# Seven experts whole and the last one by tiles: a retention and mixture-of-experts kernel on eight cores

## The chip, the cores and the metric

One Trainium2 chip, all eight of its cores. Every core runs the same program on its own two of the 16 sequences, with all weights; the cores exchange nothing. The metric is device microseconds of the slowest core for one execution.

## The reference, cut to what is computed

The input x is (16, 256, 128). It is layer-normalised to xn, and two branches read xn; the output is x plus both.

```python
# branch 1: retention with 16 heads of 8
q, k, v = xn @ W_q.T, xn @ W_k.T, xn @ W_v.T          # per head, t = 256
attn = einsum('bihd,bjhd->bhij', q, k) * decay / sqrt(8)
y = einsum('bhij,bjhd->bihd', attn, v)
yn = groupnorm(y) * gn_weight + gn_bias               # mean, var per sequence and head
a = yn @ W_o.T
# branch 2: two rounds of a mixture of 8 experts, F = 256
for _ in range(2):
    zn = z * rsqrt(mean(z*z) + 1e-6) * norm_w         # z starts as xn
    combine = router(zn)                              # top 2 of 4 groups, top 1 of 2 experts in each
    h = silu(einsum('td,efd->tef', zn, w1))
    z = z + einsum('tef,edf,te->td', h, w2, combine)
out = x + a + z
```

All experts are computed for all tokens and weighted with combine, which is zero for those not chosen.

## The kernel before

A core has 512 tokens, four tiles (0 to 3) of 128, in two halves (tiles 0, 1 and tiles 2, 3). It is written by engine: each of the five blocks (SyncE, TensorE, ScalarE, VectorE, POOL) is one instruction stream in a fixed order, and semaphores join them. In each of two rounds there are 16 steps; step s makes w1's hidden chunk s of 128 rows for all 512 tokens (`expert_up`, L419; three passes L428 to L430, because the normalised input and w1 are each split into a high part zhi, w1hi and a low part zlo, w1lo). Chunks 0 and 1 are made in halves of 256 tokens (`half_up`, L432). ScalarE's `hidden` (L657) turns a chunk into hf with Silu. Two chunks make one expert. The tables `PE_AT`, `ACT_AT`, `DVE_AT` and `POOL_AT` (L67 to L100) say behind which (round, step) each further piece of work stands in its engine's stream; each engine's `others` reads them.

Expert products: `expert_down` (L461) multiplies hf of one expert with w2 for four tiles into one of two banks, down[e % 2]. VectorE's `weigh` (L787) adds a tile, times its combine weight, to z in round one and to total in round two; s_acc counts these sums, and `acc_of` gives the count at which one is done. Experts 0 to 5 run so ("whole"), behind the steps in `PE_AT["down"]`. Experts 6 and 7 run behind step 15 in `ending` (L473), in the order of ENDING: tiles 0 and 1 of expert 6, tiles 0 and 1 of expert 7, tiles 2 and 3 of expert 6, tiles 2 and 3 of expert 7, so that the first half of the tokens is done early. The product of expert 7 first waits for the last hidden chunk.

The seam of the rounds: with the first half done, ScalarE squares one tile and VectorE the other (`square_sum`), POOL raises the mean to the power -0.5 (`mean_square_root`, L1026), VectorE normalises z to zn (`normalise`, L782), TensorE transposes zn (`norm_transpose`, L387), ScalarE copies the transposed half to zhi (`norm_high`, L636), VectorE subtracts to zlo (`norm_low`, L769). Then the same for the second half. TensorE fills in with the retention's products: `ret_earlier` (L546), transposes of half 0, `ret_av(0)`, transposes of half 1, `ret_av(1)`. Round two then starts.

Round two's further work: the router's small steps on VectorE (steps 0 to 3), with three small ones on ScalarE (`router_tanh`); the group moments of the retention on POOL, their mean over heads on TensorE behind step 3 (`ret_head_mean`, L569), copied by ScalarE (`ret_mean`); POOL's `group_affine` (step 3) and then `start_total` (L1032, step 4), which makes total = z + x and waits for the end of the router; ScalarE's `ret_norm`; TensorE's `ret_out` (step 8); VectorE's `ret_add`.

The start: SyncE loads x in two halves, then w1 in four groups of four chunks (group 0 holds chunks 0 to 3), w_proj, a table, w2 and the decay; ScalarE's queue loads the head (identity, router weights). TensorE keeps busy with WARM (30) products of zeros; then come the transposes of half 0, FILL (4) more products of zeros, and the transposes of half 1. VectorE computes layer-norm statistics, POOL three powers, and VectorE normalises tiles 0 and 1 to zn, makes w1lo of chunks 0 and 1 (for which ScalarE must have made w1hi of group 0), and then normalises tiles 2 and 3. z, for the retention, is made behind the two zlo.

The output leaves in three writes: tiles 0 and 1 together and tile 2 from SyncE, tile 3 from ScalarE's queue.

## Time and profile before

| | us |
|---|---|
| runs shown (median 83.47) | 82.55, 83.47, 85.05 |
| the profiled execution | 82.44 |
| its span, slowest core (core 3) | 80.7 |
| spans of the eight cores | 79.5 to 80.7 |
| busy in the span: TensorE, VectorE, ScalarE, POOL | 75.1, 51.0, 31.2, 9.2 |

The span runs from the first to the last instruction of the slowest core; the 1.74 us between it and the execution's time lie around it. Times in the trace count from the span's start. Busy time of TensorE is modelled, since its matmuls are pipelined: how far apart they start says more than how long each lasts. An fp32 product appears as two passes.

### The profile page before, as it was taken

What the parts mean: (1) busy time and instruction counts of PE and PEld (TensorE: products, weight loads), DVE (VectorE), ACT (ScalarE), POOL (GpSimd) and SP (SyncE); (2) the same over time, 40 slices, a digit from 0 to 9 for tenths busy, and PEclk for the clock granted to TensorE, in tenths of its full rate; (3) what the DMA queues carried; (4) which work ended last, traced back from release to release, by engine and by line L of the source; (5) the groups of instructions that cost most, each with busy time, mean ns of one, the idle gap of its engine ahead of it and who ended that gap; (6) DMA issues with size and microseconds to landing.
All of it is one profiled execution on the core that took longest, in us unless ns stands there. A gap on an engine that the chain in (4) does not pass through costs nothing.

```text
span 80.7 us, 2268 instructions; the slowest of 8 cores (79.5 to 80.7 us)
## 1 busy us (share of the span) xinstructions
PE 75.1 (93%) x752; PEld 66.3 (82%) x752; DVE 51.0 (63%) x188; ACT 31.2 (39%) x65; POOL 9.2 (11%) x26
## 2 busy tenths in 40 slices
PE   1998699999999999999999999999999999999970
PEld 1997568577999798979999978976999989999960
DVE  2981695779899699479656865175546351453770
ACT  3403363968914222222222222567572232520200
POOL 4047000000000000000000330604550000000000
PEclk9999999999999999999999999999999999999999
DMA  0949999200000000000000000000000000000012
GB/s 0 211 113 280 332 311 292 100 8 0 0 0 4 8 0 0 0 12 0 0 0 0 0 8 0 0 0 8 0 0 4 0 8 0 0 0 0 0 65 65
DMA packets 2458, 3.69 MB, mean 46 GB/s; under 512 B 272, under 2 KB 1040, under 8 KB 2448
## 3 DMA queue, kind: packets, MB, share of 16 engines
q1 hardware_dynamic: 2160, 3.41, 14.3%
q10 hardware_dynamic: 288, 0.15, 0.7%
q8 instruction: 6, 0.10, 0.5%
q14 instruction: 4, 0.03, 0.1%
HBM read 3.30 MB, written 0.26 MB: 44 GB/s over the span
## 4 chain that ended last, share of the span: by engine, by line
PE 82%; DMA 7%; issue 3%; ACT 2%; DVE 2%; SPq 1%; DVEq 0%; ACTq 0%
PE down L456 15%; PE down L458 15%; PE up L428 9%; PE up L430 8%; PE up L429 7%; DMA w1nat<-w 7%; PE yy L562 3%; PE score L500 2%; PE score L542 2%; PE up L444 2%; PE yy L553 2%; PE up L456 2%; PE up L450 1%; DVE total L802 1%; PE mix L413 1%
## 5 line engine op out<-in xcount | busy, mean ns | idle before, releaser
L662 ACT ACTIVATE hf<-up 128x512 f32<-128x512 f32 x32 | 18.9, 597 | 30.2 <-PE up L430 27.0
L456 PE MATMUL down<-w2nat,hf 128*128 128x128 f32 x112 | 21.7, 275 | 0.0
L458 PE MATMUL down<-w2nat,hf 128*128 128x128 f32 x112 | 21.7, 275 | 0.0
L456 PEld LDWEIGHTS down<-w2nat,hf 128*128 128x128 f32 x112 | 17.9, 191 | 1.1
L458 PEld LDWEIGHTS down<-w2nat,hf 128*128 128x128 f32 x112 | 17.0, 192 | 0.0
L802 DVE SCALAR_TENSOR_TENSOR total<-down,combine_tok,total 128x128 f32<-128x128 f32 x28 | 8.1, 345 | 9.5 <-PE down L458 8.0
L428 PE MATMUL up<-zhi,w1hi 128*128 128x512 f32 x28 | 13.7, 488 | 0.2
L430 PE MATMUL up<-zlo,w1hi 128*128 128x512 f32 x28 | 11.0, 395 | 0.0
L429 PE MATMUL up<-zhi,w1lo 128*128 128x512 f32 x28 | 11.0, 393 | 0.0
L802 DVE SCALAR_TENSOR_TENSOR z_more<-down,combine_tok,z_more 128x128 f32<-128x128 f32 x28 | 8.2, 345 | 3.4 <-PE down L458 3.3
L602 PE MATMUL up<-zeros 128*128 128x256 f32 x30 | 5.4, 359 | 1.6 <-DVE zeros L990 1.6
L428 PEld LDWEIGHTS up<-zhi,w1hi 128*128 128x128 f32 x28 | 5.3, 190 | 1.9 <-issue 1.5
L602 PEld LDWEIGHTS up<-zeros 128*128 128x128 f32 x30 | 5.2, 268 | 1.6 <-issue 1.6
L430 PEld LDWEIGHTS up<-zlo,w1hi 128*128 128x128 f32 x28 | 5.3, 188 | 1.2
L429 PEld LDWEIGHTS up<-zhi,w1lo 128*128 128x128 f32 x28 | 5.3, 191 | 0.7 <-issue 0.5
L1030 POOL TENSOR_TENSOR rstd<-ms,minus_half 128x2 f32<-128x2 f32 x2 | 1.5, 749 | 38.3 <-DVE squares_dve L779 38.3
L766 DVE TENSOR_TENSOR w1lo<-w1nat,w1hi 128x512 fp32r<-128x512 f32 (+1 forms) x5 | 2.8, 582 | 2.0 <-ACT w1hi L633 2.0
L633 ACT ACTIVATE w1hi<-w1nat 128x512 fp32r<-128x512 f32 x4 | 2.5, 627 | 3.2 <-DMA w1nat<-w 3.2
L950 DVE TENSOR_TENSOR A<-score,decay_sb 128x512 f32<-128x512 f32 x4 | 2.6, 686 | 1.2 <-PE yy L542 1.2
L1085 POOL TENSOR_TENSOR scales<-ab,minus_half 128x2 f32<-128x2 f32 (+1 forms) x3 | 2.4, 811 | 3.4 <-DVE ab L752 3.1
L542 PEld LDWEIGHTS score<-qmask,kT 32*64 32x64 f32 x64 | 1.9, 130 | 0.7 <-issue 0.7
L444 PE MATMUL up<-zhi,w1hi 128*128 128x256 f32 x8 | 2.4, 305 | 0.0
(154 smaller groups left out, 113.6 us busy)
## 6 DMA issues: line engine op xcount, KB each, us to landing
w1nat<-w SPq DMA_DIRECT2D x4, 256.0 KB, 6.6
w2nat<-w SPq DMA_DIRECT2D x4, 256.0 KB, 8.4
tl<-tail SPq DMA_DIRECT2D x1, 322.0 KB, 7.9
xin<-x SPq DMA_DIRECT2D x2, 128.0 KB, 2.5
wproj<-w_proj SPq DMA_DIRECT2D x1, 256.0 KB, 6.5
decay_sb<-decay SPq DMA_DIRECT2D x1, 256.0 KB, 8.4
out<-total SPq DMA_DIRECT2D x1, 128.0 KB, 1.7
hd<-head ACTq DMA_DIRECT2D x1, 81.5 KB, 2.5
```

What stands on the lines that cost most here:

```text
L428: pe.matmul(o, w1hi[:, k, :], zhi[:], start=True, stop=False)
L429: pe.matmul(o, w1lo[:, k, :], zhi[:], start=False, stop=False)
L430: pe.matmul(o, w1hi[:, k, :], zlo[:], start=False, stop=True).then_inc(s_up, 1)
L444: pe.matmul(o, w1hi[:, k, :], zhi[:, cols], start=True, stop=False, skip_group_check=True)
L456: pe.matmul(o[:, toks], hf[:, FC * e, toks], w2nat[:, FC * e, :], start=True, stop=False, skip_group_check=True)
L458: return pe.matmul(o[:, toks], hf[:, FC * e + 1, toks], w2nat[:, FC * e + 1, :], start=False, stop=True, skip_group_check=True)
L542: mm = pe.matmul(o, kT[rows, toks], qmask[rows, side::2, toks], start=True, stop=True, tile_position=(QROWS * quarter, Q * side), skip_gro ...
L602: pe.matmul(up[0][:, 0:T], zeros[:, 0:P], zeros[:], start=True, stop=True)
L662: act.activation(hf[:, k, :], up[n % 2][:, :], ACT.Silu).then_inc(s_h, 1)
L766: dve.tensor_tensor(w1lo[:, cols, :], w1nat[:, cols, :], w1hi[:, cols, :].bitcast(F32), ALU.subtract)\
L802: dve.scalar_tensor_tensor(out=dst, in0=src, scalar=combine[:, e // PG, e % PG, t:t + 1], in1=dst, op0=ALU.mult, op1=ALU.add).then_inc(s_a ...
L950: dve.tensor_tensor(A[:, item, first:first + BURST, quarter, :], score_bank[quarter][:, 0:BURST * P].rearrange("p (c n) -> p c n", c=BURST ...
```

## The change

- WHOLE becomes 7: expert 6 runs like experts 0 to 5, and only expert 7 runs by tiles in `ending`, each tile in a bank of its own (up[0], up[1], down[1], score[0]). ENDING is gone; VectorE's sums of the end go expert 6 tiles 0 to 3, expert 7 tiles 0 and 1, square sum, tiles 2 and 3.
- The expert products stand behind steps 6, 7, 9, 11, 13, 14, 15 in round one and 3, 5, 7, 9, 11, 13, 15 in round two.
- POOL's `start_total` stands at step 2, ahead of `group_affine`, and no longer waits for the router.
- At the seam ScalarE normalises tiles 0, 1 and 3, VectorE tile 2; ScalarE's order becomes square of tile 0, normalise 0 and 1, square of tile 2, zhi of half 0, normalise 3, zhi of half 1.
- w1's chunks 0 and 1 are loaded from ScalarE's queue behind the head, with a semaphore of their own; SyncE loads chunks 2 and 3. ScalarE splits chunks 0 and 1 first, then makes both zhi, then splits chunks 2 and 3.
- VectorE normalises tiles 2 and 3 directly behind tiles 0 and 1, ahead of w1lo; the router weights' low part is made behind both zlo.
- WARM becomes 24; FILL stands behind both transposes.

```diff
-WARM = 30
+WARM = 24
-WHOLE = E - 2
+WHOLE = E - 1
-    "down": ((0, 6), (0, 7), (0, 9), (0, 11), (0, 13), (0, 14),
-             (1, 6), (1, 7), (1, 9), (1, 11), (1, 13), (1, 14)),
+    "down": ((0, 6), (0, 7), (0, 9), (0, 11), (0, 13), (0, 14), (0, 15),
+             (1, 3), (1, 5), (1, 7), (1, 9), (1, 11), (1, 13), (1, 15)),
 POOL_AT = {
-    "total": (1, 4),
+    "total": (1, 2),
...
-        ending_bank = {(LAST - 1, 0): down[0], (LAST - 1, 1): score[0],
-                       (LAST, 0): up[0], (LAST, 1): up[1], (LAST, 2): down[1], (LAST, 3): down[0]}
+        ending_bank = (up[0], up[1], down[1], score[0])
...
# SyncE
-            load_weights(w1nat, w1, 0, s_w1)
+            sp.dma_start(w1nat[:, TB:WG, :], w1[0].rearrange("p (k n) -> p k n", k=WG)[:, TB:WG, :])\
+                .then_inc(s_w1[0], 16)
# TensorE, norm_transpose
-                    pe.wait_ge(s_zn, r * TI + n * TB + m + 1)
+                    if r == 0:
+                        pe.wait_ge(s_zn, n * TB + m + 1)
+                    elif (n, m) == (1, 0):
+                        pe.wait_ge(s_zn, TI + 1)
+                    else:
+                        pe.wait_ge(s_zn_act, TB * n + m + 1 - n)
# TensorE, expert_up
                 if r == 0 and k == TB:
+                    pe.wait_ge(s_w1hi[0], 2)
                     pe.wait_ge(s_w1lo[0], 2)
# TensorE
+            def ending(r):
+                pe.wait_ge(s_h, (r + 1) * K)
+                for t in range(TI):
+                    if t == TB:
+                        pe.wait_ge(s_acc, acc_of(r, WHOLE - 2, TI - 1))
                     if t == TI - 1:
+                        pe.wait_ge(s_A, QUARTERS * (BC * C // BURST - 1) + 1)
+                    down_tile(ending_bank[t], LAST, t).then_inc(s_down, 1)
...
             norm_transpose(0, 0)
+            norm_transpose(0, 1)
             for _ in range(FILL):
                 pe.matmul(up[0][:, 0:T], zeros[:, 0:P], zeros[:], start=True, stop=True)
-            norm_transpose(0, 1)
# ScalarE
+            def normalise(n, tiles):
+                act.wait_ge(s_rstd, n + 1)
+                for t in tiles:
+                    act.activation(zn[:, t, :], z[:, t, :], ACT.Copy, scale=rstd[:, t:t + 1]).then_inc(s_zn_act, 1)
...
             act.dma_start(hd[:], head).then_inc(s_head, 16)
+            act.dma_start(w1nat[:, 0:TB, :], w1[0].rearrange("p (k n) -> p k n", k=WG)[:, 0:TB, :])\
+                .then_inc(s_w1_first, 16)
...
-            weights_high(0)
+            weights_high(0, slice(0, TB))
             for n, cols, _ in halves():
                 norm_high(0, n, cols)
+            weights_high(0, slice(TB, WG))
             weights_high(1)
...
                     square_sum(0)
+                    normalise(0, range(TB))
                     square_sum(1)
-                    for n, cols, _ in halves():
-                        norm_high(1, n, cols)
+                    norm_high(1, 0, slice(0, T))
+                    normalise(1, range(TI - 1, TI))
+                    norm_high(1, 1, slice(T, ITEM))
# VectorE
+            def normalise():
+                dve.wait_ge(s_rstd, BC)
+                dve.tensor_scalar(zn[:, TB, :], z[:, TB, :], rstd[:, TB:TB + 1], None, ALU.mult).then_inc(s_zn, 1)
...
             layernorm_apply(zn, 0, 1, range(TB), s_zn)
+            layernorm_apply(zn, 0, 2, range(TB, TI), s_zn)
             weights_low(0, slice(0, TB))
-            layernorm_apply(zn, 0, 2, range(TB, TI), s_zn)
+            for n, cols, _ in halves():
+                norm_low(0, n, cols)
             dve.wait_ge(s_router_hi, 1)
             dve.tensor_tensor(router_w[:, NR:], head_of("router"), router_w[:, 0:NR].bitcast(F32), ALU.subtract)\
                 .then_inc(s_router_lo, 1)
-            for n, cols, _ in halves():
-                norm_low(0, n, cols)
...
-                for e, t in ENDING[:4]:
-                    weigh(r, e, t)
+                for t in range(TB):
+                    weigh(r, LAST, t)
                 if r == 0:
                     square_sum(0)
-                for e, t in ENDING[4:]:
-                    weigh(r, e, t)
+                for t in range(TB, TI):
+                    weigh(r, LAST, t)
                 if r == 0:
                     square_sum(1)
-                    for n, _, tiles in halves():
-                        normalise(n, tiles)
+                    normalise()
# POOL, start_total
-                pool.wait_ge(s_router, 2 * ROUTER_OPS)
```

## Rows read from the trace of the kernel before

**Rows 1.** The cores: span, granted clock
```profile
core 3: 80.7 us, clock 0.998
...
core 4: 79.5 us, clock 1.000
```

**Rows 2.** The page, part 4: the chain by engine
```profile
PE 82%; DMA 7%; issue 3%; ACT 2%; DVE 2%; SPq 1%; DVEq 0%; ACTq 0%
```

**Rows 3.** The chain in time: start, length, what
```profile
1.97 5.25 DMA w1nat<-w
```

**Rows 4.** Timeline of core 3 at the start: start, length, instruction [idle before]
```profile
5.90 1.70 POOL L1085 TENSOR_TENSOR scales<-ab,minus_half 128x2 f32<-128x2 f32 x2 [0.28 <-DVE ab L754]
...
7.29 0.63 ACT L633 ACTIVATE w1hi<-w1nat 128x512 fp32r<-128x512 f32 x1 [3.17 <-DMA w1nat<-w]
...
8.37 0.60 DVE L760 TENSOR_SCALAR zn<-xin,mv,scales 128x128 f32<-128x128 f32 x2
...
9.38 0.35 PE L444 MATMUL up<-zhi,w1hi 128*128 128x256 f32 x1
...
9.51 0.47 ACT L640 ACTIVATE zhi<-down,hd 128x256 fp32r<-128x256 f32 x1 [1.23 <-PE down L396]
...
10.09 0.48 DVE L771 SCALAR_TENSOR_TENSOR zlo<-down,hd,zhi 128x256 fp32r<-128x256 f32 x1 [0.65 <-ACT zhi L640]
...
10.49 1.11 DVE L760 TENSOR_SCALAR z_more<-xin,mv,scales 128x128 f32<-128x128 f32 x4
...
12.08 0.25 PE L413 MATMUL mix<-router_w,zhi 128*128 128x24 f32 x1
```

**Rows 5.** Timelines of core 4 and, last, core 7, the same stretch
```profile
10.97 0.25 PE L413 MATMUL mix<-router_w,zhi 128*128 128x24 f32 x1
...
1.64 6.49 PE L602 MATMUL up<-zeros 128*128 128x256 f32 x30 [1.64 <-DVE zeros L990]
```

**Rows 6.** Timeline of core 3, end of round one and the seam
```profile
39.06 0.38 PE L456 MATMUL down<-w2nat,hf 128*128 128x128 f32 x2
...
41.18 1.13 DVE L802 SCALAR_TENSOR_TENSOR z_more<-down,combine_tok,z_more 128x128 f32<-128x128 f32 x4 [1.36 <-PE down L458]
...
41.55 0.38 PE L456 MATMUL down<-w2nat,hf 128*128 128x128 f32 x2
...
45.76 0.31 ACT L647 ACTIVATE squares_act<-z_more 128x129 f32<-128x129 f32 x1 [1.51 <-DVE z_more L802]
...
46.61 0.80 POOL L1030 TENSOR_TENSOR rstd<-ms,minus_half 128x2 f32<-128x2 f32 x1 [1.16 <-DVE squares_dve L779]
...
46.81 0.50 PE L396 MATMUL mix<-hd,zn 128*128 128x128 f32 x2
...
48.27 0.44 PE L396 MATMUL down<-hd,zn 128*128 128x128 f32 x2
```

**Rows 7.** Timeline of core 3, early in round two
```profile
54.91 1.30 ACT L662 ACTIVATE hf<-up 128x512 f32<-128x512 f32 x2
...
55.04 0.18 DVE L859 TENSOR_SCALAR rt<-rt 128x16 f32<-128x16 f32 x1 [0.67 <-ACT rt L655]
...
55.12 0.40 PE L430 MATMUL up<-zlo,w1hi 128*128 128x512 f32 x1
...
55.66 0.47 PE L428 MATMUL up<-zhi,w1hi 128*128 128x512 f32 x1
...
58.34 1.19 POOL L1035 TENSOR_TENSOR total<-z_more,xin 128x512 f32<-128x512 f32 x1 [0.54 <-DVE combine_tok L896]
```

**Rows 8.** Timeline of core 3, the last products
```profile
74.96 0.39 PE L458 MATMUL down<-w2nat,hf 128*128 128x128 f32 x2
...
75.29 0.46 PE L456 MATMUL up<-w2nat,hf 128*128 128x128 f32 x2
```

**Rows 9.** Windows: length, busy of five engines, clock, DMA share, GB/s
```profile
2.50:3.00 0.50, 0.50 (x4) 0.50 (x4) 0.50 (x1) 0.27 (x2) 0.00 (x0) 1.00 0.93 269
...
4.00:4.50 0.50, 0.50 (x4) 0.50 (x4) 0.47 (x4) 0.13 (x1) 0.00 (x0) 1.00 0.14 4
```

More of the change, by code:

```diff
@@ L172, in wait @@
         eng.wait_ge(sem, value)
-ENDING = ((LAST - 1, 0), (LAST - 1, 1), (LAST, 0), (LAST, 1), (LAST - 1, 2), (LAST - 1, 3), (LAST, 2), (LAST, 3))
 def down_of(r, e, t=0):
-    if e < WHOLE:
-        return r * (WHOLE + 6) + e + 1
-    half, place = divmod(t, TB)
-    return r * (WHOLE + 6) + WHOLE + 3 * half + (1 if e < LAST else 2 + place)
+    return r * (WHOLE + TI) + (e + 1 if e < WHOLE else WHOLE + t + 1)
 def acc_of(r, e, t):
-    if e < WHOLE:
-        return (r * E + e) * TI + t + 1
-    return (r * E + WHOLE) * TI + ENDING.index((e, t)) + 1
+    return (r * E + e) * TI + t + 1
 def last_before(at):
@@ L291, in program @@
         s_w1 = [sem(f"s_w1_{g}") for g in range(NW)]
+        s_w1_first = sem("s_w1_first")
         s_w2 = [sem(f"s_w2_{g}") for g in range(NW)]
@@ L306, in program @@
         s_zn = sem("s_zn")
+        s_zn_act = sem("s_zn_act")
         s_znT = sem("s_znT")
@@ L471, in expert_down @@
                 mm.then_inc(s_down, 1)
-            def ending(r, half):
-                tiles = range(half * TB, (half + 1) * TB)
-                if half == 0:
-                    if r == 0:
-                        pe.wait_ge(s_w2[NW - 1], 16)
-                    pe.wait_ge(s_h, r * K + FC * LAST)
-                    pe.wait_ge(s_acc, acc_of(r, WHOLE - 2, TI - 1))
-                else:
-                    pe.wait_ge(s_A, QUARTERS * (BC * C // BURST - 1) + 1)
-                for t in tiles:
-                    mm = down_tile(ending_bank[LAST - 1, half], LAST - 1, t)
-                mm.then_inc(s_down, 1)
-                if half == 0:
-                    pe.wait_ge(s_h, (r + 1) * K)
-                else:
-                    pe.wait_ge(s_acc, acc_of(r, WHOLE - 1, TI - 1))
-                for t in tiles:
+            def ending(r):
[3 more added lines that the diff above has]
+                        pe.wait_ge(s_acc, acc_of(r, WHOLE - 2, TI - 1))
                     if t == TI - 1:
-                        pe.wait_ge(s_acc, acc_of(r, LAST - 1, TB - 1))
-                    down_tile(ending_bank[LAST, t], LAST, t).then_inc(s_down, 1)
+                        pe.wait_ge(s_A, QUARTERS * (BC * C // BURST - 1) + 1)
+                    down_tile(ending_bank[t], LAST, t).then_inc(s_down, 1)
             def ret_proj(m):
@@ L618, in _ @@
                     others(r, s)
-                ending(r, 0)
-                ending(r, 1)
+                ending(r)
                 if r == 0:
@@ L629, in _, with weights_high @@
         def _(act):
-            def weights_high(g):
-                act.wait_ge(s_w1[g], 16)
-                cols = slice(g * WG, (g + 1) * WG)
+            def weights_high(g, cols=None):
+                if cols == slice(0, TB):
+                    act.wait_ge(s_w1_first, 16)
+                else:
+                    act.wait_ge(s_w1[g], 16)
+                cols = cols or slice(g * WG, (g + 1) * WG)
                 act.activation(w1hi[:, cols, :].rearrange("p k n -> p (k n)"),
@@ L763, in weights_low @@
             def weights_low(g, cols=None):
-                dve.wait_ge(s_w1hi[g], 1)
+                dve.wait_ge(s_w1hi[g], 2 if cols == slice(TB, WG) else 1)
                 cols = cols or slice(g * WG, (g + 1) * WG)
@@ L780, in square_sum @@
                                          op0=ALU.mult, op1=ALU.mult, accum_out=ms[:, t:t + 1]).then_inc(s_sq_dve, 1)
-            def normalise(n, tiles):
-                dve.wait_ge(s_rstd, n + 1)
-                for t in tiles:
-                    dve.tensor_scalar(zn[:, t, :], z[:, t, :], rstd[:, t:t + 1], None, ALU.mult).then_inc(s_zn, 1)
+            def normalise():
+                dve.wait_ge(s_rstd, BC)
+                dve.tensor_scalar(zn[:, TB, :], z[:, TB, :], rstd[:, TB:TB + 1], None, ALU.mult).then_inc(s_zn, 1)
             def weigh(r, e, t):
```

3 lines of the change are left out of this document (1 added, 2 removed).

## The prediction, made before the change was run

> **What bounds the kernel now.** I read the spans of the cores first. They differ by 1.2 us, core 3 is the slowest and sets the time, and the granted clock is full [rows 1]. The chain of waits says what the span is made of: TensorE is 82% of it, a DMA 7%, other engines 2% each [rows 2]. So after the start the kernel is a TensorE stream with few holes, and I looked for the holes, stretch by stretch, in the timeline.
>
> The first hole is the start. The chain runs over the first load of w1, issued at 1.97 and 5.25 long [rows 3]. ScalarE waits 3.17 for it; VectorE's w1lo waits on ScalarE; and since the normalisation of tiles 2 and 3 stands behind w1lo on VectorE, it starts at 8.37 although its powers were there before 7.60. From there everything follows: zhi 9.51, zlo 10.09, z 10.49, first router product (logits) 12.08 [rows 4]. On core 4 that product starts at 10.97 [rows 5]: 1.11 earlier, and its span is 1.2 shorter [rows 1]. Span minus logits start is 68.6 on core 3 and 68.5 on core 4. What is won ahead of the logits is thus won in the time, on the slowest core.
>
> The second place is the end of round one. There VectorE's squares, POOL's power and the normalisation stand between the last expert and round two's transposes (46.81 and 48.27), and TensorE reaches both with almost no wait because retention work stands in between [rows 6]. The third is a small hole early in round two: the third pass of one up-product starts at 55.12 and the next product only at 55.66, because its hidden half starts on ScalarE at 54.91 [rows 7]. Passes of this kind follow each other at 0.23, so the hole is 0.31; a like one at the head mean makes it up to 0.45. The last is the end, where the last sums follow the last products [rows 8].
>
> **The change part by part.** Sums are made on the profiled execution: 82.44 us, of which the span is 80.7.
>
> *Start.* Tiles 2 and 3 are normalised ahead of w1lo, so they wait only for POOL's second power. POOL's second and third powers take 5.90 to 7.60 together, the third on twice the elements; I take the second as done at 6.65. The normalisation then starts at 6.75 instead of 8.37, 1.62 earlier. Before, logits stood 3.71 behind it (12.08 less 8.37). After, the same steps stand behind it, plus the router weights' subtraction, which is moved from ahead of the first zlo to behind the second. It has 12 columns; the second zlo, with 256, holds VectorE 0.40 (10.09 to 10.49), so I allow 0.1. So logits come at 10.56: a gain of 1.52. Two conditions:
> (a) w1's first tiles must be split by ScalarE before it can make zhi. The second zhi started 1.14 behind the normalisation (9.51 less 8.37), so it is due at 7.89; the first takes 0.37 ahead of it, the halved split some 0.45. The tiles must land by about 7.0. The whole 256 KB landed at 7.22 on this core [rows 3]; 128 KB issued some 0.2 earlier, behind the head's load on ScalarE's queue, should not be later. Bounds: no loss, or 0.3 if they land at 7.22 again.
> (b) The second half of x now shares the engines with w1's first tiles. That is bounded by nothing at all and by all of their 128 KB going ahead of it, 0.5 at the 269 GB/s of that stretch [rows 9]. I take 0.05, since VectorE comes to that half only after it has done with the first.
> Taken: minus 1.5, bounds minus 1.6 and minus 0.6 (0.3 of (a), 0.5 of (b) and a little).
>
> The Trainium skill, "DMA: Bandwidth & Descriptors", section "Issuing engines are not separate DMA queues", says that loads issued from different engines run on the same 16 DMA engines and interleave, so that only issue time is saved. No row of before has a load of w1 on ScalarE's queue. By that rule the first tiles land about when the whole did, 7.2 here, and the start gives 1.2 rather than 1.5.
>
> WARM goes from 30 to 24 and the four filling products move behind the second transposes. Core 7 was slowest with its 30, 6.49 from 1.64 on [rows 5]; at its pace (0.216 each) 24 end at 6.8, about when tiles 2 and 3 are normalised. Fill ends by 8.1 to 8.5 and the twelve half products (0.115 each) by 9.9, ahead of z's last tile at about 10. Cost nothing, covered by VectorE's chain.
>
> *End of round one.* Let R be the first pass of the product of expert 6 (41.55 before, its first half). Expert 6 now runs whole, so its four sums start only when all of it is there. For expert 5 this took from 39.06 to 41.18, 2.12 [rows 6]. Its four sums took 1.13, so 0.26 apart: tiles 0 and 1 of expert 7 then end at R+3.8 and the square sum at R+4.3. POOL's power (0.80) ends at R+5.2. ScalarE then normalises tiles 0 and 1. The trace has no such copy. By the rows it lies between 0.31 (its square of 128x129) and 0.47 (its 128x256 copy); I take 0.36, the second 0.26 later. Transposes start at R+5.75 and the second at R+6.0, against R+5.26 for the pair before: 0.35 late. ScalarE's square of tile 2 stands behind this normalisation in its queue, so it ends at about R+6.2; POOL's second power ends at R+7.05, the last two tiles at R+7.4. Their transposes stood at R+6.72 before (48.27), set by TensorE. Now TensorE waits for them, and what is behind moves by 0.65. Ending tile by tile without the stop for the last hidden half (0.11, below) wins nothing here, since TensorE waits anyway. Bounds: plus 0.2 (ScalarE at its quicker row, and every handoff at its shortest) and plus 1.0.
>
> *Round two.* Expert 0's product comes at step 3, 1.8 of TensorE work that needs only hidden halves 0 and 1. It goes ahead of the head mean, so ScalarE's mean, and the hidden half queued behind it, wait some 1.8 longer; TensorE has expert 0 and later expert 1 to do meanwhile. The hole of 0.31 to 0.45 goes: minus 0.4. What could be late next is the third expert product, which needs bank 0 emptied. The sum of expert 0 waits for router and total. The total (1.19 on POOL) was done at 59.53, behind the router's last step [rows 7]; now it starts once the group moments are done, near 53, so the sum starts when the router ends, about 58.8 with the shift of 0.65, and ends at 60. TensorE comes to the third product at about 60.7. Margin 0.7. The total now runs beside the router's first steps. If it held VectorE up for its whole 1.19, the router's wait of 0.67 for ScalarE [rows 7] would take half of that, and the margin the rest. Cost nothing; bounds minus 0.45 and plus 0.2.
>
> *End.* Passes of the last products follow each other at 0.11; behind the pair at 74.96 the next was due at 75.18 and came at 75.29 [rows 8]. That stop of 0.11 for the last hidden half goes, and TensorE's end and VectorE's last sums with it come 0.11 earlier. But the first 128 KB of output now leave 0.8 later, nearer to the last 64 KB. Minus 0.1, bounds minus 0.15 and plus 0.3.
>
> Sum: -1.5 + 0.65 - 0.4 - 0.1 = -1.35, so 81.1 in the frame of the profiled execution. The three runs shown are 82.55, 83.47 and 85.05, their lower two 0.1 and 1.0 above the profiled one. I add 0.3: 81.4.
>
> **The rivals.**
> A: the start gives little. The first tiles interleave with the rest of w1, and x's second half comes late: start minus 0.6, the rest as above, 82.3. For it: only 4 GB/s moved between 4.0 and 4.5 [rows 9], whatever was queued, so an earlier issue may run into the same pause. Against: condition (a) leaves until 7.0.
> B: the seam of the rounds costs its upper bound and round two gives nothing back: -1.5 + 1.0 + 0.2 = -0.3, 82.4. For it: a chain of eight handoffs now stands ahead of TensorE. Against: each has a row.
> C, slower: TensorE's clock. Six fewer warm products, and holes of up to 0.7 ahead of the second transposes. Core 7 ran its 30 at 0.216, twice the 0.11 to 0.12 of the half products, which is the low level (1.2 GHz) against 2.4, nearly throughout; if on such a core the rise to 2.4 GHz came only after the real work began, each us of that work costs one more. Half products and transposes, from 9.38 to 12.08 [rows 4], are 2.0 of work and 0.7 of waits, the eight logits products 0.9 more; 0.5 of the 2.9 would fall into VectorE's waits: +2.4, that is 83.8. If the two steps behind them are caught as well, another 2.5. It decides from 1.4 us of such work on. Against: at the low level the 24 last until 6.8 and the fill until 8.5, so there are hardly holes on just these cores; and core 3 kept its clock through its idle time before 9.4.
>
> **How the numbers follow.** Forecast 0.56, A 0.18, B 0.18, C 0.08. The likeliest is 81.4. Low end: start 1.6, seam 0.2, hole 0.45, end 0.15 give 80.4 in the profiled frame, and cores whose w1 lands later than here gain more: 80.0. High end: A and B lie at 82.6 to 82.7 with the 0.3, at 83.4 with the upper of the two runs' offsets; C is left out. A measurement of this kernel tells about 2% from no change, 1.65 us. The forecast's 1.35 lies just within, and it falls on either side: two thirds of it goes to faster, since a late w1 landing on one of eight cores costs the kernel before more than the one after. So faster 0.37, same 0.55 (the other third, A and B), slower 0.08 (C).
>
> **What would show it.** Right: normalisation of tiles 2 and 3 at about 6.7 and logits at 10.3 to 10.8 on the slowest core; ScalarE no longer held by w1; round two's second transposes about R+7.4 with TensorE idle ahead of them; no hole behind step 5 of round two; the sum of expert 0 directly behind the router. Wrong: w1's first tiles landing behind 7.3; warm passes at 0.21 behind 8.5; a stop of TensorE ahead of the third product of round two; ScalarE's normalise above 0.5 each.

## The result and the profile after

The changed kernel runs in 82.5 us (median of 20 runs, 81.91 to 90.51), the kernel before in 82.65 (20 runs). The ratio is 0.9942, 95% interval 0.9914 to 0.9969: 0.5 us faster, where 1.35 was forecast. The sign was right, the size was not. Nine of after's 20 executions, the profiled one among them, are slow, with a core whose granted clock is 0.979 or less; ratios and the column "slowest" below use the fast executions alone, which is why they show more of a gain than the two medians.

On core 1 of the profiled execution of after, w1's first tiles (chunks 0 and 1) came over 2 us later than on the other cores, so core 2, the slowest with a full clock, is the one to read. Cores of after, then the page's chain by engine, which is core 1's [rows 1, 2]:

```profile
core 1: 82.4 us, clock 0.979
core 2: 80.4 us, clock 1.000
...
core 7: 79.5 us, clock 1.000
```

```profile
PE 77%; DMA 9%; issue 3%; DVE 3%; ACT 2%; POOL 2%; DVEq 1%; ACTq 0%; POOLq 0%
```

The kernel falls into four stretches that any trace shows: from the start to the first router product (logits), to the first half product of round two, to the last row of passes of the last expert product, to the end of the span. Medians over the eight cores, worked out from each core's timeline (spans are given to 0.1, so the column "end" is good to 0.05); "slowest" is the median, over the executions, of the slowest core's span:

| kernel | start | seam | round two | end | slowest | ratio to before (95%) |
|---|---|---|---|---|---|---|
| before | 11.47 | 37.59 | 28.06 | 2.91 | 80.8 | |
| after | 10.82 | 38.39 | 27.34 | 3.35 | 80.2 | 0.994 (0.991 to 0.997) |
| one load | 10.39 | 38.39 | 27.34 | 3.49 | 80.2 | 0.996 (0.992 to 0.999) |
| both loads from SyncE | 10.59 | 38.39 | 27.34 | 3.58 | 80.2 | 0.991 (0.988 to 0.994) |
| changed, w1 waits | 10.34 | 38.40 | 27.33 | 3.39 | 80.3 | 0.999 (0.995 to 1.002) |
| one load, waits | 10.37 | 38.38 | 27.34 | 3.45 | 80.5 | 0.997 (0.994 to 1.000) |
| VectorE normalises | 10.77 | 37.88 | 27.33 | 3.30 | 79.9 | 0.993 (0.990 to 0.996) |
| sums by half | 10.70 | 37.99 | 27.34 | 3.12 | 80.2 | 0.988 (0.982 to 0.993) |
| no first write | 10.66 | 38.39 | 27.34 | 3.00 | 80.4 | 0.998 (0.994 to 1.002) |
| all repaired | 10.88 | 37.96 | 27.34 | 3.06 | 79.9 | 0.990 (0.987 to 0.994) |
| before, round two alone | 11.37 | 37.59 | 27.52 | 2.83 | 80.1 | 0.994 (0.991 to 0.997) |
| before, normalise first alone | 11.04 | 37.59 | 28.16 | 2.93 | 80.4 | 0.988 (0.984 to 0.992) |
| best parts | 10.97 | 37.58 | 27.52 | 2.87 | 79.4 | 0.979 (0.974 to 0.984) |
| best parts, ScalarE's queue | 10.64 | 37.59 | 27.51 | 2.87 | 79.2 | 0.983 (0.980 to 0.987) |
| best parts, w1 waits for x | 10.50 | 37.58 | 27.52 | 2.91 | 79.3 | 0.986 (0.981 to 0.991) |
| best parts, waits for half of x | 10.72 | 37.58 | 27.51 | 2.82 | 79.2 | 0.981 (0.977 to 0.984) |

So after against before: start -0.65, seam +0.80, round two -0.72, end +0.44. The last three vary less from core to core (the seam by under 0.1, the end by up to 0.5, round two by up to 0.4 on single cores of the kernels with before's end). The start varies by 0.3 to 3.2, in most profiles by 0.7 and more, and mostly decides which core is slowest. Each ratio compares a run with the kernel before in the same series of measurements, in which before's slowest core was at 80.7 to 81.2; so runs are compared by the ratio and not by "slowest". A ratio rests on 3 to 11 executions of the run (sums by half on 3, best parts and its variant with w1 waiting for x on 4).

**Start.** Core 2, timeline [rows 4]:

```profile
5.28 0.49 DVE L746 BATCH_NORM_STATS2 stats<-xin 128x6 f32<-128x128 f32 x2 [0.55 <-DMA xin<-x]
...
6.55 0.42 ACT L621 ACTIVATE w1hi<-w1nat 128x256 fp32r<-128x256 f32 x1 [2.52 <-DMA w1nat<-w]
...
7.31 0.60 DVE L759 TENSOR_SCALAR zn<-xin,mv,scales 128x128 f32<-128x128 f32 x2 [0.40 <-POOL scales L1081]
...
8.46 0.47 ACT L628 ACTIVATE zhi<-down,hd 128x256 fp32r<-128x256 f32 x1 [0.53 <-PE down L393]
...
9.04 0.48 DVE L770 SCALAR_TENSOR_TENSOR zlo<-down,hd,zhi 128x256 fp32r<-128x256 f32 x1 [0.40 <-ACT zhi L628]
...
11.11 0.25 PE L410 MATMUL mix<-router_w,zhi 128*128 128x24 f32 x1
```

The normalisation of tiles 2 and 3 (7.31) now waits for POOL's power and no longer for w1, as forecast. But VectorE waits 0.55 for the second half of x, whose statistics start at 5.28; on cores 0, 1 and 7 they start at 4.49. On core 1 it is the other load:

```profile
9.28 0.42 ACT L621 ACTIVATE w1hi<-w1nat 128x256 fp32r<-128x256 f32 x1 [4.81 <-DMA w1nat<-w]
...
13.56 0.26 PE L410 MATMUL mix<-router_w,zhi 128*128 128x24 f32 x1
```

**Seam.** Core 2, from expert 6's first pass (R = 40.55) to round two's first half product [rows 6]:

```profile
40.55 0.38 PE L454 MATMUL down<-w2nat,hf 128*128 128x128 f32 x2
...
42.67 1.13 DVE L800 SCALAR_TENSOR_TENSOR z_more<-down,combine_tok,z_more 128x128 f32<-128x128 f32 x4 [1.36 <-PE down L456]
...
45.66 0.69 ACT L642 ACTIVATE zn<-z_more,rstd 128x128 f32<-128x128 f32 x2 [1.11 <-POOL rstd L1027]
...
46.20 0.59 PE L393 MATMUL mix<-hd,zn 128*128 128x128 f32 x2 [0.64 <-ACT zn L642]
46.26 0.30 ACT L635 ACTIVATE squares_act<-z_more 128x129 f32<-128x129 f32 x1
...
46.85 0.70 POOL L1027 TENSOR_TENSOR rstd<-ms,minus_half 128x2 f32<-128x2 f32 x1 [1.28 <-ACT squares_act L635]
...
47.65 0.29 DVE L784 TENSOR_SCALAR zn<-z_more,rstd 128x128 f32<-128x128 f32 x1 [1.91 <-POOL rstd L1027]
...
48.09 0.42 PE L393 MATMUL down<-hd,zn 128*128 128x128 f32 x2 [0.26 <-DVE zn L784]
...
49.47 0.38 PE L442 MATMUL up<-zhi,w1hi 128*128 128x256 f32 x1
```

TensorE waits ahead of both transposes, 0.64 and 0.26, at R+5.65 and R+7.54 (forecast R+5.75 and R+7.4). ScalarE's square of tile 2 (46.26) stands behind its two normalisations, and POOL's second power behind that square.

**Round two.** Core 2 [rows 7]:

```profile
51.93 1.20 POOL L1031 TENSOR_TENSOR total<-z_more,xin 128x512 f32<-128x512 f32 x1
...
52.50 0.72 DVE L832 TENSOR_TENSOR beats<-logit 128x64 f32<-128x64 f32 x1
...
54.75 0.17 DVE L857 TENSOR_SCALAR rt<-rt 128x16 f32<-128x16 f32 x1 [0.16 <-ACT rt L649]
...
58.08 1.65 DVE L800 SCALAR_TENSOR_TENSOR total<-down,combine_tok,total 128x128 f32<-128x128 f32 x6 [0.18 <-DVE combine_tok L894]
```

The sum of expert 0 follows the router at once, as forecast.

**End.** Core 2: the issues of the three writes, and from the list of DMA issues their size and time to landing:

```profile
77.37 0.35 SPq L371 DMA_DIRECT2D out<-total  x1
...
77.82 0.38 SPq L374 DMA_DIRECT2D out<-total  x1
77.88 0.36 ACTq L736 DMA_DIRECT2D out<-total  x1
```

```profile
out<-total SPq DMA_DIRECT2D x1, 128.0 KB, 2.2
...
out<-total SPq DMA_DIRECT2D x1, 64.0 KB, 2.0
out<-total ACTq DMA_DIRECT2D x1, 64.0 KB, 2.3
```

Before, on core 3, the writes were issued at 77.03, 78.43 and 78.81 and took 1.7, 1.7 and 1.6. Now all three leave within 0.5 and the last takes 2.3.

### The profile page after: what moved, and what is told of

Its sections match the earlier page's. It is cut to its first block, busy times and chain, and to the rows that moved or that the text cites. A ratio compares the mean times of both kernels' runs of the same rounds, so it can differ in the third digit from the quotient of the medians.

```text
span 82.4 us, 2257 instructions; the slowest of 8 cores (79.3 to 82.4 us)
## 1 busy us (share of the span) xinstructions
PE 75.0 (91%) x746; PEld 67.3 (82%) x746; DVE 49.9 (61%) x185; ACT 32.3 (39%) x69; POOL 9.0 (11%) x26
## 3 DMA queue, kind: packets, MB, share of 16 engines
q1 hardware_dynamic: 2160, 3.28, 12.4%
## 4 chain that ended last, share of the span: by engine, by line
PE 77%; DMA 9%; issue 3%; DVE 3%; ACT 2%; POOL 2%; DVEq 1%; ACTq 0%; POOLq 0%
PE down L454 15%; PE down L456 15%; PE up L426 9%; DMA w1nat<-w 9%; PE up L428 8%; PE up L427 8%; PE up L442 2%; PE score L486 2%; PE score L528 2%; PE up L448 2%; POOL rstd L1027 2%; PE up L445 2%; PE yy L548 1%; PE mix L564 1%; DVE total L800 1%
## 5 line engine op out<-in xcount | busy, mean ns | idle before, releaser
L454 PE MATMUL down<-w2nat,hf 128*128 128x128 f32 x116 | 22.5, 275 | 0.0
L456 PE MATMUL down<-w2nat,hf 128*128 128x128 f32 x116 | 22.4, 275 | 0.0
L454 PEld LDWEIGHTS down<-w2nat,hf 128*128 128x128 f32 x116 | 18.5, 191 | 1.1
L456 PEld LDWEIGHTS down<-w2nat,hf 128*128 128x128 f32 x116 | 17.6, 192 | 0.0
L426 PEld LDWEIGHTS up<-zhi,w1hi 128*128 128x128 f32 x28 | 5.3, 190 | 1.3 <-issue 0.8
L442 PE MATMUL up<-zhi,w1hi 128*128 128x256 f32 x8 | 3.0, 378 | 2.2 <-ACT zhi L628 2.2
L621 ACT ACTIVATE w1hi<-w1nat 128x512 fp32r<-128x512 f32 (+1 forms) x5 | 2.6, 542 | 4.8 <-DMA w1nat<-w 4.8
L442 PEld LDWEIGHTS up<-zhi,w1hi 128*128 128x128 f32 x8 | 2.0, 254 | 2.4 <-issue 2.3
L448 PE MATMUL up<-zlo,w1hi 128*128 128x256 f32 x8 | 2.9, 366 | 0.0
```

Of the source, the lines that this page charges most:

```text
L426: pe.matmul(o, w1hi[:, k, :], zhi[:], start=True, stop=False)
L442: pe.matmul(o, w1hi[:, k, :], zhi[:, cols], start=True, stop=False, skip_group_check=True)
L448: mm = pe.matmul(o, w1hi[:, k, :], zlo[:, cols], start=False, stop=True, skip_group_check=True)
L454: pe.matmul(o[:, toks], hf[:, FC * e, toks], w2nat[:, FC * e, :], start=True, stop=False, skip_group_check=True)
L456: return pe.matmul(o[:, toks], hf[:, FC * e + 1, toks], w2nat[:, FC * e + 1, :], start=False, stop=True, skip_group_check=True)
```

## The experiments

**Start: which load is late, and why.** First the changed kernel with w1's group 0 in one load.

```diff
-sp.dma_start(w1nat[:, TB:WG, :], ...)      # SyncE: tiles 2, 3
+load_weights(w1nat, w1, 0, s_w1)           # SyncE: group 0
-act.dma_start(w1nat[:, 0:TB, :], ...)      # ScalarE's queue
```

> The changed kernel with one part undone: w1's chunks 0 to 3 come again in one load of 256 KB from SyncE's queue, none from ScalarE's. VectorE's and ScalarE's orders stay as changed. Theory (the load on ScalarE's queue only takes bandwidth from x, whose second half then holds up VectorE's statistics): the statistics of x's second half start at 4.5 on nearly all cores, as in the kernel before, instead of 4.5 to 5.3; tiles 0 and 1 are normalised from 5.5 to 5.8; ScalarE splits w1 at about the same time, 6.2 to 7.3; logits on the slowest core at 10.7 instead of 11.1; the time falls by 0.3 to 0.5 us against the changed kernel, to about 0.989 of the kernel before. Rival (w1's first tiles do come earlier on a queue of their own, and x is late for another reason): ScalarE splits w1 0.5 later than in the changed kernel, logits come at 11.3 or later, the time stays or rises.

In its profile x's second half is in time (statistics 4.48 in the median, 4.66 at the latest; after: 4.83 and 5.28) and logits come at 10.39. It looked like the queue's doing. The time did not follow: 0.996, where 0.989 was expected and the changed kernel has 0.994.

Then both parts of group 0 from SyncE's queue; and the kernel before, its loads included, with the order of VectorE alone changed (tiles 2 and 3 normalised ahead of `weights_low`).

```diff
-act.dma_start(w1nat[:, 0:TB, :], ...)
+sp.dma_start(w1nat[:, 0:TB, :], ...)       # ahead of tiles 2, 3
```

> The changed kernel, but w1's first tiles are a load of their own on SyncE's queue, behind x and ahead of w1's tiles 2 and 3. Theory: it is the other queue that makes x's second half late, so with all loads in one queue the statistics of that half start at 4.5 in the median (changed kernel 4.83, one load 4.48) on every core below 4.7, and logits at 10.4. w1's first tiles then land at most a little ahead of the whole group (6.6 in the run with one load), between 6.2 and 6.7, and no core has them behind 7.5. Rival: loads share the engines whatever their queue, so that another small load delays x's second half just as much: statistics at 4.7 or later, logits at 10.7.

```diff
+layernorm_apply(zn, 0, 2, range(TB, TI), s_zn)
 weights_low(0, slice(0, TB))
-layernorm_apply(zn, 0, 2, range(TB, TI), s_zn)
```

> The kernel before with one edit: VectorE normalises tiles 2 and 3 directly behind tiles 0 and 1, ahead of w1's low part. All loads, 30 warm products and the rest stay. Theory: this order holds nearly all of the start's gain, logits 11.47 to 10.4 or 10.5 in the median, the rest of the kernel as before (37.6, 28.06, 2.9), so a ratio of 0.988. Rival: the start needs its other edits too; ScalarE's split of the whole group stands ahead of zhi, and 30 warm products end at 8.1 on cores at the low clock, so logits come at 10.9 or later and the ratio is 0.994 or above.

The theory that it is ScalarE's queue falls here. With everything in SyncE's queue x's second half is late all the same: at 5.22 and 5.56 on two cores of the first, and up to 5.85 in the second, which has before's loads unchanged. And the kernel before has such executions too. In the run with round two alone, whose start is before's, core 1:

```profile
5.92 0.49 DVE L747 BATCH_NORM_STATS2 stats<-xin 128x6 f32<-128x128 f32 x2 [0.70 <-DMA xin<-x]
...
6.75 0.63 ACT L633 ACTIVATE w1hi<-w1nat 128x512 fp32r<-128x512 f32 x1 [2.19 <-DMA w1nat<-w]
...
11.67 0.25 PE L413 MATMUL mix<-router_w,zhi 128*128 128x24 f32 x1
```

x is 1.4 late there and logits come 0.2 behind the median of before: the lateness was covered. On most cores two rules hold (about one in five is later, by up to 0.6, and core 1 of after, with its lower clock, by 0.9). In before's order, logits come 4.79 behind the split of w1 (core 4: 6.18 and 10.97; core 3: 7.29 and 12.08), unless x is very late. In the changed order they come at the later of 5.83 behind x's statistics (core 2 above: 5.28 and 11.11) and 3.35 behind the split of w1. So the new order takes w1 out of the way and lays bare x. The order alone is worth 0.988, as expected, but its profile shows the rival's logits (11.04), 0.43 ahead of before's and not the 1.0 that was to carry the gain, with x late on four cores; so that ratio isn't explained by its trace.

Is it the core's own w1 that delays x? Three kernels issue w1 only when x is there (`sp.wait_ge(s_x[1], 16)` ahead of w1's loads; in the changed kernel also on ScalarE's queue), one when the first half is there (`s_x[0]`).

> The kernel of the best parts, but SyncE issues w1 and everything behind it only when both halves of x are there, so that no load of this core but the head stands beside x. Theory: the late arrival of x's second half has its cause outside of this core's own queues, since it also came in kernels whose loads are all in one queue (statistics of that half at 5.85 on one core of the kernel before with only the normalisations moved, at 5.58 on one core of the best parts). Then it stays scattered: at 4.5 on some cores, behind 4.9 on two or more of the eight. Rival: the core's own loads of w1 take the engines from x; then it starts at 4.4 to 4.55 on all eight cores. In either case w1 is issued near 4.4 instead of 2.0 and lands at 7.5 to 9, so logits come at 11 to 12.4 and the time is that of before or worse, a ratio of 0.99 to 1.01.

> The best parts with w1 issued when the first half of x is there, near 3.5 instead of 4.05. Theory one: w1 lands a fixed stretch behind its issue (2.6 to 3.1 in the run that waits for both halves), so w1's first split starts at 6.1 to 6.7 (there 6.63 to 7.13); x's second half, nearly through by then, stays at 4.48 to 4.6; logits 10.3 on nearly all cores. Theory two: when w1 lands is not set by its issue (issued at 1.97 it lands between 6.0 and 7.6 too), so the split starts at 6.6 to 7.1 in the median as before and logits stay at 10.5. Either way the ratio is 0.978 to 0.986. Rival: the second half of x is late again, behind 4.8 on two or more cores, since any load issued ahead of its landing delays it.

> The changed kernel with nothing else edited than that both loads of w1's group 0 (ScalarE's and SyncE's queue) are issued only when both halves of x are there. Theory, formed from the run in which the best parts wait for x: it is the loads of w1, from whichever queue, that make x's second half late on some cores, and issuing them ahead of x's landing brings w1 nothing. Statistics of the second half at 4.48 to 4.55 on all eight cores (changed kernel 4.49 to 5.28), w1's first tiles used from 6.4 to 7.2, none behind 7.6, logits at 10.3 to 10.7 on every core (changed kernel 10.31 to 13.56), the rest as in the changed kernel (38.39, 27.34, 3.35), so spans of 79.4 to 79.9 and a ratio of 0.985 to 0.992 where the changed kernel has 0.994. Rival: with two queues the late tiles stay (a core at 8.5 or later), or w1 lands at 7.5 and more since it is issued 2.1 later, logits at 10.9 or later, ratio 0.994 or above.

> The changed kernel with w1's group 0 in one load from SyncE, issued when both halves of x are there: the run before it (both loads wait) without ScalarE's queue. That run had x in time on all eight cores and logits at 10.3 to 10.9, but its time did not follow (ratio 0.999, where 0.985 to 0.992 was expected). Theory one: late first tiles in the two-queue load took it back, on a core or two of the executions that no trace shows. Then with one load the ratio is 0.985 to 0.991 and the slowest core of the usual execution has a span of 79.6 to 79.9 (there 80.3). Theory two: it is w1 as such, issued 2.1 later and landing now here, now there, on one core of eight, whichever the queue; then the ratio stays at 0.994 to 1.0 and the slowest core's span at 80.1 to 80.4. In both, statistics of x's second half at 4.5 on all cores of the profile and logits at 10.3 to 10.7 in its median.

Three profiles with the full wait had x at 4.47 to 4.54 on all 24 cores, and with the wait for the first half three cores were late (5.09 to 5.65): that spoke for the core's own loads, against what I had expected of the first of them (there logits came at 10.50 where 11 to 12.4 was expected, and the ratio was 0.986 where 0.99 to 1.01 was). The issue counts for little: issued near 4.1 instead of 1.97, w1's first split starts at 6.63 to 7.13, 7.00 in the median (before: 6.18 to 7.29, 6.44). But the time of the changed kernel did not follow (0.999, where 0.985 to 0.992 was expected; then 0.997 without ScalarE's queue, as the second theory of that run had it). The kernel with all repairs, which waits likewise, shows what can happen in such a kernel. Its core 5, timeline, then windows (length, busy of five engines, clock, DMA share, GB/s):

```profile
5.26 0.80 SPq L356 DMA_DIRECT2D w1nat<-w  x2
5.27 0.48 DVE L731 BATCH_NORM_STATS2 stats<-xin 128x6 f32<-128x128 f32 x2 [0.72 <-DMA xin<-x]
...
8.36 0.42 ACT L616 ACTIVATE w1hi<-w1nat 128x256 fp32r<-128x256 f32 x1 [4.39 <-DMA w1nat<-w]
...
11.71 0.25 PE L408 MATMUL mix<-router_w,zhi 128*128 128x24 f32 x1
```

```profile
3.50:4.00 0.50, 0.50 (x4) 0.50 (x4) 0.50 (x4) 0.21 (x1) 0.00 (x0) 1.00 0.04 12
4.00:4.50 0.50, 0.50 (x4) 0.50 (x4) 0.38 (x3) 0.00 (x0) 0.00 (x0) 1.00 0.02 6
4.50:5.00 0.50, 0.50 (x5) 0.50 (x4) 0.06 (x1) 0.00 (x0) 0.30 (x1) 1.00 0.08 29
```

No w1 is issued and this core's DMA engines are next to idle, and yet the last bytes of x come at 5.2; x is late on five of the eight cores (4.69 to 5.27). So the core's own loads aren't the cause, or not the only one.

The idle stretch itself is common. Core 2 of the same execution, where x was in time (4.48) and w1 was issued at 4.08, moves no more in it:

```profile
3.50:4.00 0.50, 0.50 (x4) 0.50 (x4) 0.50 (x4) 0.21 (x1) 0.00 (x0) 1.00 0.02 6
4.00:4.50 0.50, 0.50 (x4) 0.50 (x4) 0.38 (x4) 0.00 (x0) 0.00 (x0) 1.00 0.00 0
4.50:5.00 0.50, 0.50 (x5) 0.50 (x4) 0.50 (x4) 0.00 (x0) 0.31 (x1) 1.00 0.00 0
```

The kernel before has the same pause on all eight cores, 0 to 45 GB/s from 4.0 to 4.5 with w1 issued since 1.97 (on core 3: [rows 9]), against 244 to 325 from 3.0 to 3.5. In the best parts with w1 waiting for x, where x is in time on all eight cores, it had landed by 3.99 to 4.23, when w1 was issued. So x is in time where it has landed near the start of the pause, and what is left of it then can come as late as on core 5. That w1's early issue brings so little fits the pause as well, but is argued. And with the wait a late x costs twice, since w1 is issued behind it and logits come 6.44 behind x's statistics instead of 5.83. That this took the gain of the two waiting kernels back, in executions of which there is no trace, is argued and not shown. What makes the pause, and why x misses it on other cores in each execution, stays open.

**Seam.** The changed kernel with VectorE normalising all four tiles, and, apart from it, with VectorE's sums by half (the first edit is shortened, the second shown as the order of the sums, as expert and tile).

```diff
-normalise(0, range(TB)); normalise(1, range(TI - 1, TI))   # ScalarE
-normalise()                                                # VectorE: tile 2
+for n, _, tiles in halves():                               # VectorE: all
+    normalise(n, tiles)
```

> The changed kernel with one part undone: VectorE normalises all four tiles at the seam of the rounds, and ScalarE's order is square, square, zhi, zhi. Counted from the first pass of expert 6's product (R). Theory (ScalarE's square of tile 2 stands behind its own normalising, so POOL's second power and the second transposes come late): the first transposes stay at R+5.6, the second go from R+7.5 to R+6.9, round two starts at R+8.4 instead of R+8.9, and the time falls by about 0.5 us against the changed kernel. Rival (the seam is late because expert 6 runs whole and its sums start late, whoever normalises): round two stays at R+8.8 or later and the time stays within 0.15 us.

```diff
-(6,0) (6,1) (6,2) (6,3) (7,0) (7,1) squares (7,2) (7,3) squares
+(6,0) (6,1) (7,0) (7,1) squares (6,2) (6,3) (7,2) (7,3) squares
```

> The changed kernel, but VectorE adds experts 6 and 7 half by half (tiles 0 and 1 of expert 6, then of expert 7, then the squares, then tiles 2 and 3), while TensorE still makes expert 6 whole. Theory: the late first output write and the late squares both come from the order of VectorE's sums and not from the products. The first write goes 0.5 earlier, the stretch behind the last pass falls from 3.35 to about 3.0, and logits to round two's first half product from 38.39 to about 37.9; ratio 0.985 to 0.99 where the changed kernel has 0.994. Rival: the whole product of expert 6 and ScalarE's copies set the seam, and it stays at 38.3 or more; and the last write is late for its issue alone, so the stretch behind the last pass stays at 3.3.

The seam gives back 0.51 and 0.40, and the second also shortens the end by 0.23, where 0.35 was expected; its ratio is 0.988. The first's time did not follow: 0.993, where 0.5 us under the changed kernel was expected; x was late on four cores of its profile, and w1's tiles on one. The two edits together, with one load that waits:

> The changed kernel with each of its missed terms undone: one load of w1's group 0 that waits for x, VectorE normalises all four tiles, and the sums of experts 6 and 7 go half by half (expert 6's products stay whole, round two's schedule stays). Theory: the misses are these and no others, and they add. Logits at 10.4, from there to round two's first half product 37.5 (38.39 less 0.51 of the normalisation and less 0.40 of the order of sums, with before's 37.6 as the floor that TensorE's own work sets, so 37.5 to 37.7), to the last pass 27.34, behind it 3.0 to 3.1: a span of 78.4, a ratio of 0.98, as the best parts of both kernels have by another way. Rival: the two repairs of the seam are worth the same thing twice, since both free the same queue of ScalarE; then logits to round two stays at 37.9, the span at 78.7 or more and the ratio at 0.985 or above.

The rival was right: 37.96, no shorter than one of them alone. Core 2 of it, R = 39.76:

```profile
41.88 0.61 DVE L785 SCALAR_TENSOR_TENSOR z_more<-down,combine_tok,z_more 128x128 f32<-128x128 f32 x2 [1.36 <-PE down L454]
...
44.98 0.48 DVE L769 TENSOR_SCALAR zn<-z_more,rstd 128x128 f32<-128x128 f32 x2
...
45.41 0.50 PE L391 MATMUL mix<-hd,zn 128*128 128x128 f32 x2 [0.63 <-DVE zn L769]
```

Both edits make ScalarE's second square earlier, R+5.71 in the changed kernel. VectorE's normalising takes the copies from ahead of it (R+4.60 on core 3 of that run); the sums by half leave it behind the copies, but start the whole chain 0.4 earlier (R+5.31 on core 2). Together they don't add, for VectorE's own queue: its eight sums start at R+2.12, when all of expert 6 is there, and the first normalisation stands behind all of them and comes at R+5.22, though POOL's first power is done at R+4.62. So of the seam's 0.80, either repair takes 0.4 to 0.5, and 0.3 to 0.4 stays in all three runs (37.88 to 37.99 against 37.59). The rest goes where before's seam comes back whole (37.59 in the best parts); that it is expert 6 made whole, and no other part of the new ending, is argued from the sums' late start.

**End.** The changed kernel without the first write, so that half of the output is not written:

```diff
-sp.wait_ge(s_acc, acc_of(1, LAST, TB - 1))
-sp.dma_start(out...[0], total[:, 0:TB, :]...).then_inc(s_out, 16)
```

> The changed kernel without its first output write (tiles 0 and 1, 128 KB, from SyncE); that half of the output is not written. Theory (three writes that leave within 0.5 us take each other's bandwidth): the last write takes 1.6 from issue to landing as in the kernel before, instead of 2.1 to 2.3, SyncE issues tile 2's write right at its sum, and the span behind TensorE's last pass goes from 3.5 to about 2.9: 0.6 us faster than the changed kernel. Rival (the tail is longer for the order of the sums, not for the writes): the span behind the last pass stays above 3.3.

The end falls from 3.35 to 3.00, near before's 2.91. The two writes left take 1.8 each (core 2), where 1.6 was expected. So most of the loss is the three writes in flight together; the rest is the last issue, which comes 1.08 behind the last row of passes instead of 0.99. The time does not show it: 0.998, where 0.6 us under the changed kernel was expected, with x late or w1's tiles late on three cores of this profile.

**Round two alone**, in the kernel before:

```diff
-             (1, 6), (1, 7), (1, 9), (1, 11), (1, 13), (1, 14)),
+             (1, 3), (1, 5), (1, 7), (1, 9), (1, 11), (1, 13)),
-    "total": (1, 4),
+    "total": (1, 2),
-                pool.wait_ge(s_router, 2 * ROUTER_OPS)
```

> The kernel before with one part of the change alone: in round two the expert products stand behind steps 3, 5, 7, 9, 11 and 13, and POOL's total stands at step 2 without its wait for the router. Theory (the holes of TensorE behind steps 3 to 6 are covered): TensorE's way from round two's first half product to its last pass goes from 28.15 to about 27.5, the time falls by 0.5 to 0.7 us, 0.992 to 0.994 of the kernel before. Rival (the total beside the router's first steps makes the first expert sum late, and the product of expert 2 waits for its bank): a stop of TensorE ahead of the third product, no gain.

Round two shrinks by 0.54 and the ratio is 0.994: this part alone is worth as much as the whole change.

**The best of both.** Before's seam and end, with the changed round two and start (w1's group 0 in one load); and the same with the changed start in full.

> The kernel before (its seam and its interleaved end stay) with the changed start, w1's group 0 in one load from SyncE, and the changed round two. Theory: the gains of start and round two are independent of each other and of the seam, so the parts add. First logits 10.4 in the median of the cores as in the run with one load (before 11.47), from there to round two's first half product 37.6 as before, from there to the last pass 27.5 as in the run with round two alone (before 28.06), behind it 2.9 as before. Sum 78.4 where before has 80.0, a ratio of 0.98. Rival: what the start wins is taken back later by a load that does not move with it (w1's later groups, w2), so that logits to round two's first half product grows to 38.1 or more and the ratio is 0.987 or above.

> The kernel of the best parts with the changed start in full: w1's first tiles from ScalarE's queue behind the head, tiles 2 and 3 from SyncE. Theory one: the queue brings nothing ahead (the tiles land between 6.0 and 7.5, as the whole group does) and now and then one core gets them behind 8.5, as in three of the five runs so far that load this way; median ratio 0.98 like the best parts' 0.979, within 0.005, with a core at 8.5 to 9.3 in one profile out of two. Theory two: the queue also costs in the usual run, through x's second half: statistics at 4.9 or later in the median and a ratio of 0.985 or above. Theory three, that of the change: the tiles are there earlier, 6.0 in the median, and the ratio is 0.975 or below.

0.979 and 0.983, with intervals that overlap; the two with waits lie at 0.981 and 0.986. All four beat both kernels, and the runs don't tell them apart. The seam, round two and the end are to 0.05 what the parts had alone, so these add. The start is not what was expected (10.97 for 10.4): x was late on four cores. ScalarE's queue brings w1's tiles no earlier than the whole group comes (split at 6.61 to 7.17; before 6.18 to 7.29). In three of six profiles that load this way, one core had them behind 8.5, in no other profile; three cores of 48 are too few to call it the queue's doing.

## Why the prediction was wrong

**Start, minus 1.5: the failing step.** It gave 0.65 in the profile's median, with x's second half late, a term that condition (b) put at 0.05. Two things in it. Its size was read on core 3, which had w1 latest of all (12.08). The median core had 11.47, and the new order did not bring logits before 10.30 on any core (4.48 and 5.83), so 1.16 was to be had there. And condition (b), "I take 0.05, since VectorE comes to that half only after it has done with the first", took x's landing as fixed. Its statistics start behind 4.8 on some core of eleven of the sixteen profiles, up to 1.4 late, with before's start too, where the wait for w1 [rows 4] hid it: that 1.16 was x's cover. The time is that of the slowest of eight cores, so a lottery on w1 was exchanged for one on x: 0.65 in the median of the profile, and 0.5 in the time, all terms together. Condition (a) held on seven cores, where the tiles were split at 6.15 to 7.04, and failed on core 1 (9.28), the sign of being wrong that the prediction had named. Rival A's number for the start, 0.6, came out in the profile, and half of its reason: x's second half was late, but without a second queue as well, and the tiles were in time on those seven cores. Rival A also pointed at the pause of [rows 9], behind which x's last bytes came on core 5 above. The Trainium skill, "DMA: Bandwidth & Descriptors", section "Issuing engines are not separate DMA queues", says that the queue saves only issue time. The runs agree: 6.15 to 7.04 with it on those seven cores, 6.18 to 7.29 before for the whole group.

**End of round one, plus 0.65: right, a little small.** 0.80 was measured, within its bounds, and the transposes came within 0.15 of where they were put. It counted 0.35 for the first transposes and left the second to ScalarE's queue; the experiments say that either repair would have taken half.

**Round two, minus 0.4: right, too small.** 0.54 alone, and 0.72 in the changed kernel, where the stop of 0.11 for the last hidden half goes as well; either is past its bound of 0.45. POOL's total did hold VectorE up: the comparison at 52.50 took 0.72, beside a total of 1.20 that ended at 53.13, and takes 0.21 on core 3 of before:

```profile
52.79 0.21 DVE L834 TENSOR_TENSOR beats<-logit 128x64 f32<-128x64 f32 x1
```

As put there, the router's wait for ScalarE took it (0.67 before, 0.16 now). The Trainium skill, "SBUF — State Buffer", section "Who interferes with whom", has the rule that fits: an operation of VectorE with two inputs in SBUF contends with one of GpSimd (POOL) that reads SBUF; the trace agrees.

**End, minus 0.1, bounds minus 0.15 and plus 0.3: wrong in sign and outside its bounds.** Plus 0.44 behind the last row of passes; with the stop's 0.11, which this term counted and which lies ahead of them, plus 0.33. The step saw that the first 128 KB leave "nearer to the last 64 KB" and priced it at nothing in its sum; each write takes 0.3 to 0.7 longer in company.

**Rival C** shows on core 1 of the profile. Its TensorE had no work from 8.0 to 10.2, waiting for w1, and then the granted clock is 0.50, the lower level, over the real work (windows, as above):

```profile
9.00:10.00 1.00, 0.00 (x0) 0.00 (x0) 0.20 (x1) 0.72 (x3) 0.00 (x0) 0.96 1.08 362
10.00:11.00 1.00, 0.80 (x3) 0.74 (x4) 1.00 (x4) 1.00 (x4) 0.00 (x0) 0.50 0.94 319
```

Logits come 4.28 behind the split of w1 instead of 3.35, and the core's span is 82.4. So here the loss that C describes came with a late w1; the fewer warm passes show no cost on core 2, where the 24 end at 6.55 and the transposes at 6.80 wait for VectorE. WARM and FILL were not varied apart.

The sum: start 0.4 to 0.85 less than forecast (10.37 in the runs where x was in time, 10.82 here), seam 0.15 more, end 0.43 more (0.33 against -0.1), round two 0.2 better (0.61 without the stop, against 0.4): 0.8 to 1.2 missed. In the time 0.85 of the 1.35 is missing, near the lower end of that; the profile's medians alone add up to -0.13, in an execution with x late on five cores. The runs of the parts say it in time, each good to 0.3 or 0.4: the order of VectorE alone gains 1.0 (0.988), where the start was put at 1.5; the four kernels with before's seam and end gain 1.2 to 1.7 (0.986 to 0.979), so the new seam and end cost 0.7 to 1.2, where the sum had 0.55. The range of the prediction has a slip: A and B, at 82.3 and 82.4, already hold the added 0.3, and its high end of 83.4 counts it again.

## What to carry to other kernels

Where a wait is removed, read the arrival of every other input on every core, not on the slowest one alone: what was covered sets the time next, and with eight cores the worst of eight draws counts. Where products are made whole to save stops, look at the sums behind them, which start only when the whole is there, and at the writes that then leave together. Try the parts of a change one by one: here two were worth 2% together and two others gave most of it back.

## What was not expected of the hardware

Loads that have a core's DMA engines to themselves can end late: 12, 6 and 29 GB/s moved on core 5 from 3.5 to 5.0, while it waited for the end of 128 KB. All eight cores of before pause near that time, 0 to 45 GB/s from 4.0 to 4.5, with loads issued and not landed. And issuing w1 2.1 earlier brought its first split 0.56 ahead in the median (6.44 against 7.00).
